# Expert blocks' slot rows loaded two blocks ahead, and a 64-row tile for the bounds' matmul of attention 0

**Profile.** How to read it: one execution, slowest core, us unless ns; L and a number is a source line. 1 busy time by engine, 2 the same in 40 slices (tenths; PEclk the granted TensorE clock), 3 DMA queues, 4 the chain that set the end, 5 groups by cost and what they waited for, 6 DMA issues and landing times.

```text
span 2972.5 us, 43966 instructions; the slowest of 8 cores (2890.7 to 2972.5 us)
## 1 busy us (share of the span) xinstructions
PE 2510.2 (84%) x15108; PEld 1177.8 (40%) x15108; DVE 1304.7 (44%) x1952; ACT 1400.2 (47%) x2076; POOL 225.5 (8%) x226
## 2 busy tenths in 40 slices
PE   4889999995699999979988988685878889687876
PEld 2433333332344444433322322232445666445554
DVE  3547543227685287255475432272212222122238
ACT  4635778992485086055346789544212112112213
POOL 0000000005000000000000000004000000000032
PEclk9988999997899999989989999897989999889988
DMA  7099988904035565554886010203466676657576
GB/s 158 29 162 162 163 144 125 115 3 89 1 60 87 103 107 82 74 120 64 135 127 100 1 30 1 81 1 127 153 222 213 214 237 217 226 178 247 201 252 241
DMA packets 122723, 375.69 MB, mean 126 GB/s; under 512 B 10864, under 2 KB 59760, under 8 KB 109584
## 3 DMA queue, kind: packets, MB, share of 16 engines
q0 software_dynamic: 63488, 236.70, 39.4%
q1 hardware_dynamic: 57696, 134.94, 15.3%
q10 hardware_dynamic: 1328, 1.26, 0.1%
HBM read 412.42 MB, written 136.84 MB: 185 GB/s over the span
## 4 chain that ended last, share of the span: by engine, by line
PE 64%; DMA 13%; DVE 7%; ACT 7%; issue 5%; another core or an unknown queue 1%; POOL 1%; SPq 1%; DVEq 0%; ACTq 0%; POOLq 0%
PE ps L1312 7%; PE ps L1291 7%; PE ps L1781 7%; DMA XSLa<-x_by_slot 6%; PE ps L1001 5%; PE ps L978 5%; PE ps L1932 4%; PE ps L934 4%; ACT PT L1061 4%; PE ps L651 3%; PE ps L1008 3%; PE ps L631 3%; DMA XSLb<-x_by_slot 3%; PE ps L984 3%; PE ps L1821 2%
## 5 line engine op out<-in xcount | busy, mean ns | idle before, releaser
L1056 ACT ACTIVATE PT<-ps,BIASC 128x512 bf16<-128x512 f32 (+3 forms) x640 | 352.1, 622 | 100.6 <-PE ps L988 55.5
L1061 ACT ACTIVATE PT<-ps,BIAP,KVC 128x1024 bf16<-128x1024 f32 (+1 forms) x320 | 321.6, 1087 | 82.6 <-PE ps L988 52.6
L1795 ACT ACTIVATE SG<-ps 128x256 bf16<-128x256 f32 (+1 forms) x188 | 85.8, 456 | 424.8 <-PE ps L1906 227.8
L978 PE MATMUL ps<-QW,ARK 64*128 64x512 bf16 (+3 forms) x1280 | 234.0, 360 | 61.1 <-ACT PT L1061 43.5
L1001 PE MATMUL ps<-PT,ARV 128*64 128x512 bf16 (+3 forms) x1280 | 244.2, 377 | 11.7 <-DVE OC L1148 7.1
L1008 PE MATMUL ps<-PT,CONES 128*64 128x512 bf16 (+3 forms) x1280 | 230.6, 356 | 4.5
L1291 PE MATMUL ps<-XB,WBF 128*128 128x512 bf16 x1024 | 225.0, 383 | 2.7 <-DVE FR L1365 2.7
L1906 PE MATMUL ps<-XTS,WGU 128*128 128x256 bf16 x1984 | 221.6, 273 | 1.2 <-DVE XTS L1893 1.2
L1312 PE MATMUL ps<-WBF,HID 128*128 128x512 bf16 x1024 | 221.3, 379 | 0.0
L1152 DVE RECIPROCAL LC<-LC 128x512 f32<-128x512 f32 x64 | 214.5, 3352 | 6.6
L1906 PEld LDWEIGHTS ps<-XTS,WGU 128*128 128x128 bf16 x1984 | 194.0, 98 | 29.3 <-issue 1.3
(11 more groups left out here) (255 smaller groups left out, 3449.9 us busy)
## 6 DMA issues: line engine op xcount, KB each, us to landing
we_gu_bf<-we_gu POOLq DMA_DIRECT2D x16, 2048.0 KB, 21.4
WBF<-w_ff POOLq DMA_DIRECT2D x32, 1024.0 KB, 9.6
we_d_bf<-we_d POOLq DMA_DIRECT2D x16, 1024.0 KB, 9.2
x_by_slot<-ZERO SPq DMA_DIRECT2D x2, 7936.0 KB, 169.4
SWa<-ws_gu_bf SPq DMA_DIRECT2D x13, 1024.0 KB, 5.2
WBKV<-w_qkv POOLq DMA_DIRECT2D x4, 2048.0 KB, 25.7
ws_gu_bf<-ws_gu POOLq DMA_DIRECT2D x1, 8192.0 KB, 86.3
XSLa<-x_by_slot SPq DMA_DIRECT2D x16, 512.0 KB
```

What stands on the lines that cost most here:

```text
L978: s = E.matmul(PS[b0 + hi][:, f:TQ], ARK[r, pr * T + kt * 128:pr * T + (kt + 1) * 128], qtile(qw, pr)[r, f:TQ], start=True, stop=not is0 a ...
L1056: E.activation(pt(i, hi)[:, f:TQ], PS[b0 + hi][:, f:TQ], AF.Exp, scale=0.125, bias=BIASC[:, k:k + 1]).then_inc(at_e.sem, at_e.tick((l, i)))
L1061: E.activation(both(i)[:, :, f:TQ], PSALL[:, b0 * TQ:(b0 + 2) * TQ].rearrange("p (h q) -> p h q", h=2)[:, :, f:TQ], AF.Exp, scale=KVC[:, 4 ...
```

**Starting point.**

| what | value |
|---|---|
| time, median of 3 runs | 2997.43 us (2966.77 to 3116.11) |
| the profiled execution, its own time | 2974.19 us |
| its span, slowest core (core 5) | 2972.5 us |
| spans of the other cores | 2890.7 to 2954.0 us |
| TensorE busy | 2510.2 us (84%) |
| ScalarE busy | 1400.2 us (47%) |
| VectorE busy | 1304.7 us (44%) |
| attention 0, 210 to 490 us: TensorE, ScalarE busy | 262.42 of 280 us, 187.63 of 280 us |
| attention 0, 560 to 630 us: TensorE, ScalarE busy | 68.48 of 70 us, 65.73 of 70 us |
| expert blocks, 2330 to 2530 us: TensorE busy, DMA share | 173.59 of 200 us, 0.68 |
| expert blocks, 2640 to 2870 us: TensorE busy, DMA share | 187.68 of 230 us, 0.64 |

**Task.**

```python
x = L0_attn_x                                        # (8, 2048, 1024)
x = _layernorm(x + attn0(x))     # 16 heads of 64, smeared keys, alibi slopes, causal softmax
x = _layernorm(x + ffn0(x))      # 1024 -> 4096 -> 1024, relu of a sine transform
x = _layernorm(x + attn1(x))     # quantised keys and values, causal softmax
x = _layernorm(x + moe(x))
# moe: 16 experts, top 2 of a softmax gate, 1024 -> 512 -> 1024, plus a shared expert 2048 wide
g = jnp.einsum('td,ehd->teh', xt, We_gate)
u = jnp.einsum('td,ehd->teh', xt, We_up)
h = jax.nn.silu(g) * u
y_all = jnp.einsum('teh,edh->ted', h, We_down)
y = jnp.sum(take_along_axis(y_all, inds) * scores, axis=1)
y = y + sigmoid(xt @ Wsg.T) * (silu(xt @ Ws_gate.T) * (xt @ Ws_up.T) @ Ws_down.T)
```

**Patch.** A block's turn in the SyncE queue used to begin with the load of the rows of block j+1; it now begins with that of block j+2, and block 0 has one too. The load of block j+2 waits for the turn of block j, which had the same buffer. The first two loads stay where they were. In attention 0, L984 reads 64 rows of each half instead of 32; the constant `NEGE` has its -1 in the rows 64q + h, and zeros elsewhere.

```diff
         for h in range(NH):
-        for q in range(4):
-            nege16[32 * q + h, h, :] = -1.0
+        for q in range(2):
+            nege16[64 * q + h, h, :] = -1.0
...
                 if is0:
                     for hi in range(2):
-                        r = slice(hi * 64, hi * 64 + 32)
+                        r = slice(hi * 64, hi * 64 + 64)
                         h = 2 * pr + hi
                         s = E.matmul(PS[b0 + hi][:, f:TQ], NEGE[r, h * 128:(h + 1) * 128],
                                      half(AUXR, qw)[r, f:TQ], start=False, stop=kt < qw * 4, tile_position=(hi * 64, 0))
...
                 elif s[0] == "blk":
                     j = s[1]
-                    if 0 < j < NB - 1:
-                        sp_slot_rows(E, j + 1)
+                    if j + 2 < NB:
+                        sp_slot_rows(E, j + 2)
                     for g in range(4):
                         sp_y_write(E, j, g)
```

**Forecast.** The prediction took TensorE to bound the expert blocks, waiting for the next block's rows, and the first 192 units of attention 0. Its sum was 2985 - 113 - 18, about 2855 us, with 2805 to 2915 us 8 times in 10.

**Outcome.** The kernel now needs 3.7% less time.

The change makes the kernel 3.7% faster: the ratio to the kernel before is 0.9633, 95% interval 0.9516 to 0.9751. The median of the four runs is 2901.99 us (2872.22 to 3092.26); in two of them one die ran at a lower clock, and the ratio and all that follows leave such runs of any kernel out. The profiled executions took 2974.19 us before and 2872.22 us after, 102 us less, and are compared on their slowest cores: core 5 before, core 0 after.

A forecast was written before the change was run, and what follows sets the result against it.

The forecast's parts named there:

- Nearly all of the rows' wait goes: Expert blocks: loads issued one block earlier remove nearly all of TensorE's 128.9 us wait for the next block's rows.
- The wait also slows what follows: Expert blocks: work behind a rows' wait runs at a lower clock; 1.5 us for each of 15 odd blocks, some 22 us.
- The down weights' wait was hidden behind that of the rows and should show: Expert blocks: down weights, issued as late as the rows, cost 2.5 us a pair, 35 to 40 us in all.
- 0.08 us for each of 320 units of attention 0: Attention 0: scores to bounds inside one tile shape; 15 us in the first 192 units, 3 in the last 128, about 18.
- Together: Expert blocks: net gain of 129 + 22 - 38, about 113 us.
- The base: Whole kernel: the time before the change, 2985 us, from which the gains were subtracted.
- The feared rival: Expert blocks: down and gate weights' gathers replace the rows' wait entirely; only attention's gain left, about 2965 us; within 2% 0.11.

**Why the forecast had the right direction, and was 20 to 30 us too generous.**

The forecast was 131 us off a base of 2985 us, so 2855 us. The profiled executions fell by 102 us, from 2974.19 to 2872.22 us; the ratio of all comparable runs, 0.9633 (0.9516 to 0.9751), is 110 us of 2985. The main cause of the measured gain is the wait of TensorE for the next block's rows in the expert blocks, 128.9 us before and 0 after; about half of it returned as a wait for the down weights, 64.6 us where there had been 2.5.

- Nearly all of the rows' wait goes: right, it was 0 on every core. With the rows' loads moved and nothing else, the expert blocks took 642.7 us, against 729.1 us before and 645.6 us with the whole change.
- The wait also slows what follows, some 22 us more: right in kind, 16 to 18 us by TensorE's busy time in the blocks (595.3 us before, 577.3 us with the whole change, 579.0 us with the rows' loads alone), as the granted clock rose from 0.92 to 0.95. Not all comes back, since the new waits slow what follows them too, which the forecast did not count: behind 13 of the 16 the output took 4.9 us or more instead of 3.7. With no down weights gathered for odd blocks TensorE is busy for 555.1 us at a granted clock of 1.00, 22 us less.
- The down weights' wait was hidden behind that of the rows and should show, 2.5 us a pair, 38 us: the mechanism was right, and its size is the term that failed. It measured 4.0 us a pair, 62 us more than before (at least 58, since the trace lacks the record of each block's first output matmul). The forecast gave no working for the 2.5 us, where the trace before had a measure: the rows of the second block were mostly issued 0.6 us after the down weights, in the same burst, and kept TensorE waiting 7.1 us on average (106.9 us in 15 waits of 2.9 to 13.1). The down weights, twice their size and needed 1 us later, could hardly be on time without that wait; this is an argument after the fact. With the down weights moved ahead of the gate and up weights in GpSimd's queue the wait fell to 16.2 us and the blocks to 584.7 us, so what made them late was chiefly the 2 MB in front of them.
- 0.08 us for each of 320 units of attention 0, less where ScalarE is nearly full, 18 us in all: right, 21.2 us. The step from scores to bounds fell by 0.10 us (0.33 to 0.23); the step from there to the values stays at 0.31 us. The last 128 units, where 3 us were expected since ScalarE was 94% busy, gave a little more: between 560 and 630 us ScalarE did 67.96 us of work for 65.73, about 3% faster. An estimate from that is 5 us of the 154 us that 128 units took at 1.20 us each. With the 64-row tile alone, attention 0 took 436.5 us for 459.4 us, and the stretch behind it stayed at 1459 us for 1462.
- Together: the blocks' stretch gave 83.5 us where 113 was forecast. Of the 29.5 us that are missing, 24 are the down weights' wait (62 for 38) and 4 the clock (18 for 22).
- The base: 2985 us lay among the comparable times of the kernel before (2954.3 to 2997.4 us), but the terms were read from an execution of 2974 us; from it they would have given 2843 us. The miss in the terms is therefore larger than 2855 against 2872 us makes it look.
- The feared rival, that the weights take the whole place of the rows' wait, did come half true, in that the down weights took half of it and the gate weights none. With no down weights gathered for odd blocks the blocks take 560.7 us, of which TensorE works 555.1 us: that is what is left when neither rows nor down weights are waited for.

**What to carry to other kernels.**

When a wait ends last, look at what was issued beside it and is needed a few us later: its own lateness is hidden behind the first wait and becomes the new one, here at half the size. Then order each queue by when a transfer is needed, not by when its buffer comes free; here issuing the down weights ahead of the gate and up weights was worth about 50 us more (median 2821 against 2872 us, the ratio to the kernel before 0.9486, 0.9419 to 0.9552), as the transfer that went first had 32 us to spare and the one behind it 8.
Where matmuls of different tile shapes alternate, padding a small one with zeros to its neighbour's shape costs nothing when the duration goes by columns, and saves the change of shape: 0.10 us for each where TensorE is the limit, 21 us over 320 units, of which ScalarE nearly held the last 128.

**What the runs showed of the hardware.**

- A 64-row tile and a 32-row tile of 512 columns take the same 0.39 us; only the step to the neighbour differs, 0.23 us inside a shape and 0.31 to 0.33 us across shapes, all at a granted clock of 1.00 of full speed.
- Before the change, on the slowest core, the turns took 1.83 to 1.87 us instead of 1.05 after every idle stretch of 3.6 us or more, and 1.05 us after every one of 2.9 us or less. After the idle stretch of 13.07 us the granted clock was 0.50 in every 2 us up to 2550 us, some 5 us after TensorE had started again, and 1.00 from 2552 us. The length of the idle stretch alone does not decide: on core 0 a turn took 1.05 us after 4.19 us, and only the output behind it was slow (4.95 us for 14 matmuls), and after the change the output ran at full speed behind only 3 of the 16 new waits (3.71 us for 15 matmuls, behind 3.31, 3.34 and 4.21 us), and slowly behind others as short:

```profile
2608.95 6.08 PE L1932 MATMUL ps<-WD,HTS 128*128 128x512 bf16 x15 [4.18 <-DMA WD<-we_d_bf,EBI]
2751.18 5.23 PE L1932 MATMUL ps<-WD,HTS 128*128 128x512 bf16 x15 [2.54 <-DMA WD<-we_d_bf,EBI]
```

- In the profiled executions of all six kernels, TensorE on the cores of one die stands still for some 20 to 45 us in all in the shared expert's stages ahead of the blocks, and on the other die for 5 to 12 us, in one wait for the shared expert's weights. On the first die nothing accounts for it: the idle time is put down to issue, or to another engine that stood still as well:

```profile
2052.99 3.57 PE L1781 MATMUL ps<-XB,SWb 128*128 128x512 bf16 x8 [15.08 <-issue]
2070.40 1.87 PE L1781 MATMUL ps<-XB,SWc 128*128 128x512 bf16 x4 [13.84 <-ACT SG L1795]
```

This is core 0 after the change. Before it was the other die that had this (core 5, pieces of 13.0 and 19.7 us). Since the slowest core was on such a die both times, it is not in the difference between the two kernels. Its cause was not looked into.
